# A recommendation tower: early tables picked from for two pairs at once, resident tables two at a time, one pool of four PSUM banks

**Profiler page.** How to read it: one execution, slowest core, us unless ns; L and a number is a source line. 1 busy time by engine, 2 the same in 40 slices (tenths; PEclk the granted TensorE clock), 3 DMA queues, 4 the chain that set the end, 5 groups by cost and what they waited for, 6 DMA issues and landing times.

```text
span 418.5 us, 8208 instructions
## 1 busy us (share of the span) xinstructions
PE 372.4 (89%) x3060; PEld 354.1 (85%) x3060; DVE 287.7 (69%) x846; ACT 179.1 (43%) x393; POOL 249.4 (60%) x268
## 2 busy tenths in 40 slices
PE   0677689995999999999999999999999999997966
PEld 0666579995999899998999999989998999887865
DVE  1899988885895588738892789558955887345120
ACT  2345544444454354445443445244533644434202
POOL 3777777771777567776777677767776776000000
PEclk9999999996999999999999999999999999999969
DMA  8999325251535252634362344334352524023300
GB/s 235 290 277 281 117 59 145 58 159 31 130 103 122 74 126 73 149 84 114 88 150 74 109 102 133 91 98 108 88 124 81 131 69 86 17 33 55 59 12 1
DMA packets 67963, 45.35 MB, mean 108 GB/s; under 512 B 52193, under 2 KB 59481, under 8 KB 67924
## 3 DMA queue, kind: packets, MB, share of 16 engines
q1 hardware_dynamic: 55716, 16.29, 18.0%
q0 software_dynamic: 8320, 17.06, 15.2%
q10 hardware_dynamic: 3888, 11.49, 8.7%
HBM read 39.05 MB, written 5.76 MB: 107 GB/s over the span
## 4 chain that ended last, share of the span: by engine, by line
PE 75%; DVE 12%; DMA 4%; issue 4%; SPq 2%; ACT 1%; ACTq 0%; DVEq 0%
PE ps_t L372 31%; PE ps_g L400 21%; PE ps_m L420 10%; DVE onehot L575 10%; PE ps_t L386 6%; PE ps_m L433 6%; DMA ids_b<-in_ids_rows 2%; DMA z_scratch<-zs 2%; SPq L278 1%; DVE zs L595 1%; SPq L298 1%; PE ps_m L441 1%; DVE table_lo L583 1%; DMA arrived<-z_scratch 0%; ACT w_hi L520 0%
## 5 line engine op out<-in xcount | busy, mean ns | idle before, releaser
L352 POOL DMA_INDIRECT x<-in_tbl,idx x260 | 248.6, 956 | 103.4 <-issue 72.9
L575 DVE TENSOR_SCALAR onehot<-ids_b,row_id 125x256 fp32r<-125x256 int32 x576 | 179.1, 381 | 75.5 <-PE ps_t L372 65.8
L372 PE MATMUL ps_t<-onehot,table_lo 125*128 125x256 f32 x576 | 150.6, 298 | 30.6 <-DVE onehot L575 17.5
L372 PEld LDWEIGHTS ps_t<-onehot,table_lo 125*128 125x128 f32 x576 | 111.4, 193 | 37.7 <-issue 24.4
L372 PE MATMUL ps_t<-onehot,table_hi 125*128 125x256 f32 x576 | 143.0, 285 | 0.0
L372 PEld LDWEIGHTS ps_t<-onehot,table_hi 125*128 125x128 f32 x576 | 111.7, 194 | 0.0
L400 PE MATMUL ps_g<-xt 128*108 128x108 f32 x1024 | 107.4, 258 | 2.4 <-DVE zs L595 2.4
L400 PEld LDWEIGHTS ps_g<-xt 128*108 128x108 f32 x1024 | 102.9, 175 | 3.4 <-DVE zs L595 2.9
L490 ACT COPY xt<-ps_t 128x256 f32<-128x256 f32 x78 | 52.5, 673 | 113.3 <-PE ps_t L372 113.3
L595 DVE COPY zs<-ps_g 27x216 f32<-27x216 f32 (+4 forms) x160 | 54.8, 371 | 23.2 <-PE ps_g L400 21.7
L514 ACT COPY zs<-ps_g 27x216 f32<-27x216 f32 (+4 forms) x160 | 46.6, 328 | 31.6 <-PE ps_g L400 30.8
(11 more groups left out here) (50 smaller groups left out, 191.8 us busy)
## 6 DMA issues: line engine op xcount, KB each, us to landing
z_scratch<-zs SPq DMA_DIRECT2D x64, 87.8 KB
arrived<-in_tbl SPq DMA_DIRECT2D x12, 448.0 KB
ids_b<-in_ids_rows ACTq DMA_DIRECT2D x8, 640.0 KB
x<-in_tbl,idx POOLq DMA_INDIRECT x260
ids_b<-in_ids_rows ACTq DMA_DIRECT2D x8, 512.0 KB, 3.6
arrived<-z_scratch SPq DMA_DIRECT2D x32, 58.5 KB
dn<-in_dense_cols ACTq DMA_DIRECT2D x8, 128.0 KB, 2.1
arrived<-z_scratch SPq DMA_DIRECT2D x16, 52.0 KB
```

Of the source, the lines that this page charges most:

```text
L352: pool.indirect_dma_start(x[:, n % XR, i, :], None, table, bass.IndirectOffsetOnAxis(ap=idx[:, v * TPP + tl, f:f + 1], axis=0))\
L372: mm = nc.tensor.matmul(ps_t[:, n % 2, 0:CW], tables[k][part][:, c * D:(c + 1) * D], onehot[0:VP, c, :], start=(c == 0 and part == 1), sto ...
L575: last = nc.vector.tensor_scalar(onehot[0:VP, c, :], ids_k, row_id[0:VP, c:c + 1], None, ALU.is_equal)
```

**Old kernel.**

| what | value |
| --- | --- |
| time, median of 3 runs | 419.36 us (419.0 to 419.73) |
| the profiled execution's own time | 420.35 us |
| its span in the trace | 418.5 us |
| busy, whole span: TensorE, VectorE, ScalarE, GpSimd | 372.4, 287.7, 179.1, 249.4 us |
| TensorE busy, 0 to 40 us | 20.31 us |
| TensorE busy, 40 to 80 us | 34.01 us |
| TensorE busy, 200 to 250 us | 49.34 us |
| VectorE busy, 200 to 250 us | 36.37 us |
| GpSimd busy, 200 to 250 us | 36.64 us |
| TensorE waiting for one-hots, whole span | 21.0 us in 20 waits |

**Task.**

```python
e = jnp.stack([tbl_f[ids[:, f]] for f in range(26)], axis=1)
combined = jnp.concatenate([dense[:, None, :], e], axis=1)
z = jnp.einsum('bfd,bgd->bfg', combined, combined)[:, iu, ju]     # iu, ju = triu_indices(27, k=1)
h = jnp.concatenate([z, dense], axis=1)
h = jnp.maximum(h @ W_top1 + b_top1, 0.0)      # 479 x 512
h = jnp.maximum(h @ W_top2 + b_top2, 0.0)      # 512 x 256
y = h @ W_top3                                 # 256 x 1
```

**Change tried.**

`pick` for the first two pairs becomes `both`: one pass over a table with one-hots of 512 columns, 256 for each pair, into one PSUM bank. The first stage now makes all twelve picks of pairs 0 and 1 and eleven of their sixteen transposes; the phase of pair 0 has no picks left and takes three of the other five transposes, the phase of pair 1 two. In later phases the nine tables are picked from in five jobs, four of two tables and one of one. A one-hot instruction covers both tables of a job. The one-hot buffer has two halves of 1024 columns, each handed over as a portion: two 512-column one-hots, or four of 256 columns. Picks, transposes and layers share four PSUM banks in turn. The transposes of the last step of the phase of pair 6 move into the phase of pair 7; pair 6 has a `zt` room of its own; the first product block of the second layer waits for each block of the first by itself; the ids of the first two pairs come in five smaller loads.

```diff
+JOBS = [(k, min(k + 2, OH)) for k in range(0, OH, 2)]
+EARLY_IDS = [(0, 2), (2, 4), (4, 7), (7, OH)]
...
 def first_features():
-    works = [("table", 0), ("table", 1), ("dense", 0)]
-    turns = [("turn", 0, tl, j) for tl in range(TPP) for j in range(len(groups_of(0)))]
...
+    turns = turns_of(0) + turns_of(1)
+    works = [("table", 0), ("begin",), ("table", 1), ("dense", 0), ("both", 0), ("table", 2), ("dense", 1)]
+    for k in range(1, OH + EXTRA):
+        works += [("both", k), turns[k - 1]]
+        if k + 2 < OH + EXTRA:
+            works.append(("table", k + 2))
+    works.append(("w1",))
+    return works, turns[OH + EXTRA - 1:]
...
-def phase(u, pairs):
+def phase(u, pairs, late):
     v = u + 1
-    more = v < pairs
+    more = EARLY <= v < pairs
     works = [("dense", v)] if more else []
-    picks = picks_of(v) if more else []
+    picks = [("pick", v, j) for j in range(len(JOBS))] if more else []
+    turns = turns_of(v) if more else []
+    slots = [[turns[n] for n in shared(len(turns), STEPS, k)] for k in range(STEPS)]
+    if u == 0:
+        for n, k in enumerate((0, 3, 6)):
+            slots[k].append(late[n])
+        late = late[3:]
+    elif u == 1:
+        for n, turn in enumerate(late):
+            slots[n].insert(0, turn)
+    elif v == pairs:
+        slots[1] += late[:1]
+        slots[2] += late[1:]
+    if v == pairs - 1:
+        late = slots[STEPS - 1]
+        slots[STEPS - 1] = []
...
-        if k == STEPS - 2 and not u:
-            works.append(("w1",))
...
-        onehot = sb("onehot", [P, VC, CW], F32R)
+        onehot = sb("onehot", [P, 2, PW], F32R)          # PW = 4 * CW
...
-        ps_t = psum("ps_t", [P, 2, TG * P])
+        ps = psum("ps", [P, TB, TG * P])                 # TB = 4
         ps_g = psum("ps_g", [P, 2, GQ, P])
-        ps_m = psum("ps_m", [P, 2, 2 * CW])
...
-            def pick(v, k):
...
+            def portion_of(work, c, n):
+                at = portion_place[work, c]
+                ks = range(*JOBS[work[2]]) if work[0] == "pick" else [work[1]]
+                width = EARLY * CW if work[0] == "both" else CW
+                pe.wait_ge(onehot_made, at + 1)
+                for i in range(n):
+                    for m, k in enumerate(ks):
+                        first = (i * len(ks) + m) * width
+                        for part in (1, 0):
+                            mm = nc.tensor.matmul(ps[:, banks[work][m], 0:width],
+                                                  tables[k][part][:, (c + i) * D:(c + i + 1) * D],
+                                                  onehot[0:VP, at % 2, first:first + width],
+                                                  start=(c + i == 0 and part == 1),
+                                                  stop=(c + i == VC - 1 and part == 0))
+                mm.then_inc(*((onehot_used, 1) if c + n < VC else (ps_ready, 1)))
+
+            def both(k):
+                wait_for_room("both", k)
+                pe.wait_ge(low_ready, k + 1)
+                for c in range(0, VC, 2):
+                    portion_of(("both", k), c, 2)
+
+            def pick(v, j):
+                wait_for_room("pick", v, j)
+                size = PW // (CW * len(range(*JOBS[j])))
+                for c in range(0, VC, size):
+                    portion_of(("pick", v, j), c, size)
...
-                        if m == 0 and k == M1 - 1:
-                            pe.wait_ge(mlp_moved, layer_place["mlp1", u, M1 - 1] + 1)
+                        if m == 0:
+                            pe.wait_ge(ps_moved, place["mlp1", u, k] + 1)
...
+            def move_both(k):
+                n = place["both", k]
+                act.wait_ge(ps_ready, n + 1)
+                feature = NX + k if k < OH else NX - 1 - (k - OH)
+                nc.scalar.copy(xt[:].rearrange("p i b f -> p (i b) f")[:, :, feature], ps[:, banks["both", k][0], :]).then_inc(ps_moved, 1)
...
-            def make_onehot(v, k):
...
+            def make_onehots(at):
+                work, c, n = portions[at]
+                if work[0] == "both":
+                    i, k = early_part[work[1]]
+                    dve.wait_ge(early_ids_loaded[i], 16 * EARLY)
+                    ids_k = early_ids[i][0:VP, :, k, :]
+                    width = EARLY * CW
                 else:
...
+                    ids_k = ids_b[0:VP, first:end, :]
+                    width = (end - first) * CW
+                if at >= 2:
+                    old, old_c, old_n = portions[at - 2]
+                    if old_c + old_n < VC:
+                        dve.wait_ge(onehot_used, inner[at - 2])
+                    else:
+                        dve.wait_ge(ps_ready, place[old] + 1)
+                for i in range(n):
+                    last = nc.vector.tensor_scalar(onehot[0:VP, at % 2, i * width:(i + 1) * width]
+                                                   .rearrange("p (k n) -> p k n", n=CW), ids_k,
+                                                   row_id[0:VP, c + i:c + i + 1], None, ALU.is_equal)
+                last.then_inc(onehot_made, 1)
+
+            def make_rest(*work):
+                at = portion_place[work, 0] + 2
+                while at < len(portions) and portions[at][0] == work:
+                    make_onehots(at)
+                    at += 1
+                for first in range(at, min(at + 2, len(portions))):
+                    make_onehots(first)
```

More of the change, by code:

```diff
@@ L35 @@
 XR = 5
+TB = 4
 DN = 3
@@ L43 @@
 OH_HALVES = [(0, -(-OH // 2)), (-(-OH // 2), OH)]
+JOBS = [(k, min(k + 2, OH)) for k in range(0, OH, 2)]
+EARLY_IDS = [(0, 2), (2, 4), (4, 7), (7, OH)]
 def extras(v):
-    return EXTRA_OF[v] if v < EARLY else 0
-def picks_of(v):
-    return list(range(OH, OH + extras(v))) + list(range(OH)) if v else list(range(OH + extras(v)))
+    return EXTRA if v < EARLY else 0
 def groups_of(v):
@@ L66, in shared, with turns_of @@
     return range(n * k // steps, n * (k + 1) // steps)
+def turns_of(v):
+    return [("turn", v, tl, j) for tl in range(TPP) for j in range(len(groups_of(v)))]
 def first_features():
-    works = [("table", 0), ("table", 1), ("dense", 0)]
-    turns = [("turn", 0, tl, j) for tl in range(TPP) for j in range(len(groups_of(0)))]
[L73 to L76, removed]
+    turns = turns_of(0) + turns_of(1)
+    works = [("table", 0), ("begin",), ("table", 1), ("dense", 0), ("both", 0), ("table", 2), ("dense", 1)]
+    for k in range(1, OH + EXTRA):
+        works += [("both", k), turns[k - 1]]
         if k + 2 < OH + EXTRA:
             works.append(("table", k + 2))
[L79 to L82, removed]
-def phase(u, pairs):
+    works.append(("w1",))
+    return works, turns[OH + EXTRA - 1:]
+def phase(u, pairs, late):
     v = u + 1
-    more = v < pairs
+    more = EARLY <= v < pairs
     works = [("dense", v)] if more else []
-    picks = picks_of(v) if more else []
-    turns = [("turn", v, tl, j) for tl in range(TPP) for j in range(len(groups_of(v)))] if more else []
+    picks = [("pick", v, j) for j in range(len(JOBS))] if more else []
[14 more added lines that the diff above has]
+        slots[STEPS - 1] = []
     if u >= 2:
@@ L94, in phase @@
     for k in range(STEPS):
-        works += [("pick", v, picks[n]) for n in shared(len(picks), STEPS, k)]
+        works += [picks[n] for n in shared(len(picks), STEPS, k)]
         if k == 1 and u >= 2:
@@ L101, in phase @@
             works.append(("mlp2", u - 1))
-        now = [turns[n] for n in shared(len(turns), STEPS, k)]
-        works += now[:1] + [("dots", u, k)] + now[1:]
+        works += slots[k][:1] + [("dots", u, k)] + slots[k][1:]
         if k == H + 1 and u and more:
@@ L132, in dlrm_tower @@
     TD = VC * D
+    PW = 4 * CW
     assert D == P and V == VP * VC and VP <= P and NF * NK == NF * (NF - 1) // 2
-    program = first_features()
+    program, late = first_features()
     for u in range(NP):
-        program += phase(u, NP)
+        works, late = phase(u, NP, late)
+        program += works
     program += last_perceptrons(NP)
[L142 to L145, removed]
-    last_of = {}
[L147 to L150, removed]
+    inflow = [work for work in program if work[0] in ("both", "pick", "turn")]
+    layers = {"mlp1": M1, "mlp2": M2, "mlp3": 1}
+    made = []
+    for work in program:
+        if work[0] in layers:
+            made += [work + (m,) for m in range(layers[work[0]])]
+        elif work in inflow:
+            made.append(work)
+    place = {work: n for n, work in enumerate(made)}
+    last_of = {}
+    for work in inflow:
+        pairs = range(EARLY) if work[0] == "both" else work[1:2]
+        for v in pairs:
+            for tl in range(TPP):
+                if work[0] != "turn" or work[2] == tl:
+                    last_of[v, tl] = place[work]
+    banks, room_after, used_by = {}, {}, [-1] * TB
+    for n, work in enumerate(made):
+        first = sum(len(taken) for taken in banks.values())
```

(175 more changed lines are left out.)

34 lines of the change are left out of this document (12 added, 22 removed).

**Effect.** New time over old: 1.0158, so slower.

The changed kernel took 426.12 us, the median of 4 runs (424.55 to 428.15), against 419.55 us before (419.0 to 420.25): a ratio of 1.0158 with a 95% interval of 1.0112 to 1.0204, so 1.6% slower. The profiled execution took 428.15 us, the longest of the four, and its span is 426.0 us (the other three: 422.7 to 424.2 us); of before it was 418.5 us. TensorE is as busy as it was, 374.7 against 372.4 us; GpSimd went from 249.4 to 277.7 us with the same 260 gathers, and VectorE from 287.7 to 238.5 us.

A forecast was written before the change was run, and what follows sets the result against it. TensorE was taken to bound the kernel from 108 us, VectorE before. A gain of 15 us at the second pair's dots, zero for later phases and 1 us less at the end gave 404 us, range 394 to 414 us.

The forecast's parts named there:

- the second pair's dots would begin near 93 instead of 108.35 us: Start of pair 1's dots, after a first pair's start near 74 us and about 18 us more: 15 us gained.
- these 15 us: Gain at the second pair's first dots, 93 instead of 108.35 us, claimed for the path that sets the end.
- some 18: First to second pair's dots: eight dots of 1.52 us, three transposes and a wait for weights, about 18 us.
- the 3 us of waiting for the first layer's weights: Between the first and second pair's dots: some 3 us of waiting, counted within the about 18 us.
- 5.0 us a table: First stage on VectorE: 8 x 0.49 + 1.11 us per table; twelve such steps end the stage near 73 us.
- 0.49 us for a 512-column one-hot: First stage on VectorE: 0.33 us for 256 columns plus 0.16, if the compare grows as the casts do.
- 74 us: Start of the first pair's dots, after the first stage: near 74 instead of 60.4 us.
- The later phases: Phases keeping 256-column matmuls: change put at zero, small stalls against what four PSUM banks take away.
- small stalls in the double picks: Later phases: a portion takes 0.94 us on TensorE against 0.98 on VectorE, two buffers; stalls where VectorE just evicted dots.
- The end: End of the kernel: 1 us less, for transposes moved into the last phase.
- The way to a slower kernel that was named: 512-column compare at twice the price, 0.66 us, a table 6.4 us, double picks stalling about 1 us; slower had 0.08.
- Its figure of 431 us: Time for the slower case: the start gains nothing and six phases lose 3 us or more each, about 431 us.

**Why the prediction was wrong.**

**The main cause.** GpSimd's gathers of table rows became the path up to 125 us: with about half of the first two pairs' gathers left out the kernel took 414.4 instead of 426.1 us. The forecast said that the second pair's dots would begin near 93 instead of 108.35 us, and that these 15 us are gained on the path that sets the end. The first half nearly held, in part by luck: they began at 96.6 us, since the first stage ended 7 us later than forecast but the step from the first pair's dots to the second's took 15.6 us (80.99 to 96.57) instead of some 18; the 3 us of waiting for the first layer's weights in it did not come. The second half is the step that failed. It counted VectorE and TensorE and left out the gathers on GpSimd, which the change brings onto the path. The work of the second pair's picks no longer stands between the transposes, so TensorE asks for gathered rows sooner; and the gathers come more slowly, one in 1.63 instead of 1.25 us between 10 and 75 us, beside the 512-column one-hots.

TensorE waited 10.4 us for them, 7.9 of these behind the second pair's first dots, and the 11.6 us of lead became a lag of 4.6 us at pair 0's first layer (133.8 against 129.2 us). With only 29 gathers in place of 56 for the first two pairs that layer started at 120.3 us and the kernel took 414.4 instead of 426.1 us: 11.7 us, more than the whole loss of 6.6 us. That is about half of the 22 us between forecast and measurement. In the traces the 7.5 us between the two spans (418.5 and 426.0 us) are 4.6 us at pair 0's first layer and 4.0 in the five phases after it, less 1.0 at the end.

**Why the gathers slowed.** With the early one-hots made 256 columns at a time, the median gather went back from 1.18 to 0.94 us and no wait for gathers was left, but VectorE needed 6.07 instead of 5.23 us a table, and the kernel took 422.9 us. With 512 columns by a compare of two tensors the gathers were at 0.95 us too, a table at 6.26 us, and the kernel at 423.6 us. So it is the fast one-source compare at 512 columns that GpSimd pays for, and both other forms of the one-hots that were run lengthen the first stage, by 6.6 and 7.7 us. The later phases say the same: between 130 and 350 us 35 of 167 gathers took over 1.1 us in the changed kernel, and 4 of 170 with the tables picked one at a time and so with one-hots of 256 columns. The Trainium skill, "SBUF — State Buffer", section "Who interferes with whom", says that VectorE in a two-port mode, which `tensor_scalar`, the operation of the one-source compare, can enter, and GpSimd lock each other out of a shared pair of ports. The traces agree in part: with the two-tensor compare the median gather was as fast as before (0.95 us), though ten of 44 took over 1.3 us. They add that one-source compares of 256 columns hardly slowed the gathers (0.94 us), and on the number of columns the section says nothing. The lock itself is in no row here; it is the likeliest reading, not shown.

**The size of the wait's price.** From the second pair's first dots to pair 0's first layer it took 37.2 us (96.57 to 133.77), and 26.0 us with the gathers thinned out. Of the 11.2 us between them 7.9 are waits (2.60 + 0.43 + 4.91). After the two longer ones of these, and after the wait of 2.48 us ahead of the first pair's dots, TensorE ran at its lower clock, as the stretches of the changed kernel show (length, TensorE's busy time and instructions, granted clock, DMA share, GB/s):

```profile
80.33:83.75 3.42, 3.42 (x19) 0.52 0.14 38
100.85:104.00 3.15, 3.15 (x15) 0.50 0.62 130
129.80:135.00 5.20, 5.20 (x28) 0.52 0.23 59
```

At half the clock, 1.2 instead of 2.4 GHz, the 8.35 us of the last two lose about 4 us by estimate, which is the rest of 3.3 us and a little more. The kernel before has one such stretch as well, after 4.7 us of idle time up to 100.2 us (granted 0.59 from 101 to 105 us).

**The mark.** Even the thinned-out 26.0 us are 5.0 more than the 21.0 us of the kernel before (108.19 to 129.22), and no gather explains these. The forecast measured its gain at the second pair's first dots, but the two kernels do not have the same work ahead of that point: before, one table's pick for the third pair stood there, and in the changed kernel it comes behind, with two transposes left over from the first stage. TensorE has 224 instead of 200 matmuls in the stretch and is busy 24.7 instead of 20.9 us; the rest is 1.3 us of idle time. So a part of the 15 us was work put off, and without any wait for gathers the kernel, at 414.4 us, stayed far from the forecast of 404 us.

**The first stage** was forecast at 5.0 us a table, with 0.49 us for a 512-column one-hot. It took 5.23 us, as VectorE's timeline shows:

```profile
42.56 1.21 DVE L673 TENSOR_TENSOR table_lo<-arrived,table_hi 125x1024 fp32r<-125x1024 f32 x1
43.69 1.66 DVE L656 TENSOR_SCALAR onehot<-zs,row_id 125x512 fp32r<-125x512 int32 x4
45.93 1.95 DVE L656 TENSOR_SCALAR onehot<-zs,row_id 125x512 fp32r<-125x512 int32 x4 [0.58 <-PE ps L415]
47.79 1.20 DVE L673 TENSOR_TENSOR table_lo<-arrived,table_hi 125x1024 fp32r<-125x1024 f32 x1
```

The one-hots took 0.42 to 0.49 us each, so this term held; what the sum left out is the 0.58 us in each table in which VectorE waits for TensorE to free a half of the one-hot buffer. The dots began at 81 instead of 74 us because of the slower step, a wait for a gather (2.48 us) and a hold-up near 30 us, where ScalarE stood 9.3 us for a load of dense features with the next table's rounding behind it, and VectorE lost 3.0 us.

**The later phases** were put at no change, with small stalls in the double picks made up by the four PSUM banks. The stalls were there and nothing made them up: a phase went from 44.35 to 45.0 us, the first and the last of the five to 45.4 and 45.25, with TensorE equally busy (43.7 us in both). The mechanism was named and mis-sized; with the tables picked one at a time phases took 44.1 to 44.4 us and the kernel 422.6 us, 3.5 us less. No run put single picks and thinned gathers together.

**The end** was put at 1 us less, and from pair 5's first layer to the end it took 66.6 against 67.7 us; with the gathers thinned out, where the end has the same work, it took 67.7 us, so the hit is not firm. The way to a slower kernel that was named, a 512-column compare at twice the price, did not come: 507 against 381 ns. Its figure of 431 us does not follow from its own terms either: six phases of 3 us more make 437.

**What to carry to other kernels.**

When a change shortens a stage, write down for each engine that feeds the stage after it how much it must deliver by when; an engine that runs without a break at its own pace, as the gathers did with 1.25 us each, is a bound waiting behind the one removed. At that pace the 80 gathers that had started by 124.1 us would have been through near 6.5 + 80 x 1.25 = 106.5 us. That the old pace would have been enough is this estimate, not shown: no run kept it without a longer first stage. Measure a lead at a point that has the same work ahead of it in both kernels. And a faster instruction on one engine may slow another: compare the durations of the untouched engines in both traces before anything else.

Where two buffers feed TensorE, a larger portion per hand-over needs its maker to be clearly faster than its user; at near equal times (0.95 to 0.98 us against 0.90 to 1.13 us here) small waits come to 0.65 us or more in a phase.

**What the runs showed of the hardware.**

A one-hot of 512 columns by the one-source compare came every 0.42 to 0.49 us, one of 256 every 0.31 us (5.02 / 16), and one of 512 by the two-tensor compare every 0.65 us. Beside the first the median gather of 128 rows took 1.18 us and the longest 1.99 us, beside the other two 0.94 and 0.95 us, the longest 1.36 and 1.44 us. Which part of a gather is held up, no run showed.
